# The size check of h in a graph-attention kernel: GpSimd multiplies and adds in place of ScalarE squares with an accumulator

## What was changed

The two operations of 128x512 float32 run on POOL for each pair of tiles: a product of `h` with itself into `met_h[:, 0]`, and its addition to a running sum in `met_h[:, 1]`. The four ACT squares of a batch go (32 in all), 128 operations on POOL come. The bound that the maximum is compared with is unchanged. `scrap_h` goes, `met_h` grows from 32 to 1024 columns and is set to zero once, and ACT's copy of h now also waits for the check of the batch before the last.

```diff
-        met_h = sb("met_h", [P, 4 * B])
+        met_h = sb("met_h", [P, 2, 2, D])
...
+            def most_h(g):
+                b, m = g // 4, g % 4
+                pool.wait_ge(hs_copied, g * 4 + 4)
+                if g == 0:
+                    pool.wait_ge(met_zeroed, 1)
+                for t in range(m * 4, m * 4 + 4, 2):
+                    pool.wait_ge(h_checked, 4 * g + t % 4)
+                    src = hs[:, b % 2, t:t + 2, 0:D]
+                    pool.tensor_tensor(met_h[:, 0, :, :], src, src, ALU.mult).then_inc(h_checked, 1)
+                    pool.wait_ge(h_checked, 4 * g + t % 4 + 1)
+                    pool.tensor_tensor(met_h[:, 1, :, :], met_h[:, 1, :, :], met_h[:, 0, :, :], ALU.add).then_inc(h_checked, 1)
...
@@ POOL, the loop over quads
                 if c == 1 and 0 <= k - 3 < U:
                     head_scale(k - 3)
+                if 2 <= n < 6:
+                    most_h(n - 2)
+                for t in turned_at(n, 6, 7):
+                    if t % 4 == 3:
+                        most_h(t // 4)
...
@@ ACT
                     act.wait_ge(lc_made, (b - 1) * 2)
+                    act.wait_ge(h_checked, (b - 1) * 16)
                 act.activation(hs[:, b % 2, m, :], hp[:, t % 2, 0:HL], ACT.Copy).then_inc(hs_copied, 1)
-
-            def square_h(g):
-                b, m = g // 4, g % 4
-                act.wait_ge(hs_copied, g * 4 + 4)
-                act.wait_ge(h_checked, g)
-                act.activation(scrap_h[:].rearrange("p (t d) -> p t d", t=4), hs[:, b % 2, m * 4:m * 4 + 4, 0:D],
-                               ACT.Square, accum_out=met_h[:, g:g + 1]).then_inc(h_checked, 1)
...
@@ ACT, the loop over quads
-                if 2 <= n < 6:
-                    square_h(n - 2)
...
-                for t in turned_at(n, 6, 7):
-                    if t % 4 == 3:
-                        square_h(t // 4)
...
@@ DVE, at the end and at the start
-                dve.wait_ge(h_checked, 4 * B)
+                dve.wait_ge(h_checked, 16 * B)
...
-                                   (2, met_h[:], ALU.max),
+                                   (2, met_h[:, 1, :, :].rearrange("p t d -> p (t d)"), ALU.max),
...
+            dve.memset(met_h[:], 0.0).then_inc(met_zeroed, 1)
```

More of the change, by code:

```diff
@@ L107, in main_path @@
         sq = sb("sq", [P, IT, E])
-        scrap_h = sb("scrap_h", [P, 4 * D], BF16)
         s_head = sb("s_head", [P, 2, IT])
@@ L155, in main_path @@
         m_zeroed = sem("m_zeroed")
+        met_zeroed = sem("met_zeroed")
         m_checked = sem("m_checked")
@@ L627, in check_all @@
                 dve.tensor_reduce(worst[:, 0:1], worst_adj[:], AX.X, ALU.max).then_inc(viol_step_dve, 1)
-                for i, met, op in ((1, met_exp[:, 0, :], ALU.max), (2, met_h[:], ALU.max),
+                for i, met, op in ((1, met_exp[:, 0, :], ALU.max), (2, met_h[:, 1, :, :].rearrange("p t d -> p (t d)"), ALU.max),
                                    (3, rden[:].rearrange("p k t -> p (k t)"), ALU.max), (5, met_exp[:, 1, :], ALU.min)):
```

## What the kernel has to compute

```python
# x (8, 2048, 256) f32, adj (8, 2048, 2048) of 0 and 1; H = 4 heads of E = 64
h = einsum('bnd,hde->bhne', x, W)
e_src = einsum('bhne,hte->bhtn', h, a_src)          # T = 5 types; adj has type 1 alone
e_dst = einsum('bhne,hte->bhtn', h, a_dst)
weight = leaky_relu(sum_t (adj == t + 1) * (e_src[t, i] + e_dst[t, j]), 0.01)
weight = where(adj == 0, -1e9, weight)
dst = softmax(weight) @ h + bias
out = layernorm_per_head(relu(dst) + h) * gamma + beta
result = layernorm(x + out)
```

## The kernel as it stood

| | |
|---|---|
| time, median of 3 runs | 1380.96 us (1372.05 to 1390.73) |
| time of the profiled execution, and its span | 1374.35 us, 1372.6 us |
| busy: PE, DVE, ACT, POOL | 1205.2, 1263.3, 1245.6, 392.3 us |
| share of the chain that ended last: PE, ACT, issue, DVE | 77%, 10%, 9%, 1% |
| PE matmuls of L771, all 32768 | 1091.7 us busy |
| ACT signs, L433, 1024 of 128x1024 | 1088.1 us busy, 1159 ns each |
| POOL TENSOR_SCALAR 128x8 of L344 and of L350 | 199 ns and 1368 ns each |
| POOL at L344, waiting for DVE's sums | 815.1 us |
| granted clock of PE, mean | 0.969 |

### Profiler output for the unedited kernel

The page is one execution under the profiler, slowest core; times in us unless marked ns, Lnnn a source line. Parts: engine busy times, 40 slices in busy tenths (PEclk is TensorE's granted clock), DMA queues, the critical chain, the costliest instruction groups (busy, mean ns, idle before and its releaser), DMA issues.

```text
span 1372.6 us, 72409 instructions
## 1 busy us (share of the span) xinstructions
PE 1205.2 (88%) x33312; PEld 1166.2 (85%) x33312; DVE 1263.3 (92%) x2267; ACT 1245.6 (91%) x1393; POOL 392.3 (29%) x325
## 2 busy tenths in 40 slices
PE   6699989989899898989999888998989899997970
PEld 4599988988899888989989888988989899897970
DVE  3788899999999899999999999999999999999965
ACT  2999999999999898999999998999999989999930
POOL 1002133142323323232332422332242233233322
PEclk9799999999999999999999999999999999999995
DMA  9733476574856647485655758557475855547341
GB/s 155 118 57 80 65 125 112 88 99 99 126 111 107 129 71 103 120 125 104 102 112 95 102 112 126 105 86 140 69 110 116 131 96 88 80 81 134 75 70 62
DMA packets 112260, 140.28 MB, mean 102 GB/s; under 512 B 5264, under 2 KB 102672, under 8 KB 111952
## 3 DMA queue, kind: packets, MB, share of 16 engines
q0 software_dynamic: 66032, 66.07, 43.0%
q1 hardware_dynamic: 44960, 67.84, 14.9%
q10 hardware_dynamic: 960, 1.70, 0.4%
HBM read 219.09 MB, written 17.17 MB: 172 GB/s over the span
## 4 chain that ended last, share of the span: by engine, by line
PE 77%; ACT 10%; issue 9%; DVE 1%; DMA 1%; POOL 0%; SPq 0%; DVEq 0%; ACTq 0%; POOLq 0%
PE acc L771 70%; ACT s L433 8%; PE hp L753 7%; ACT scrap_h L405 1%; DMA sbc<-scratch_rows 1%; ACT vh L442 1%; DMA wT<-in_wT 0%; DMA scratch_rows<-srow 0%; ACT hs L399 0%; DVE att L672 0%; PE hp L803 0%; POOL r_head L353 0%; DVE bn_row L643 0%; ACT sq L447 0%; PE acc L758 0%
## 5 line engine op out<-in xcount | busy, mean ns | idle before, releaser
L771 PEld LDWEIGHTS acc<-vh,gn 128*128 128x128 fp8e4 x32768 | 1079.5, 98 | 142.6 <-issue 124.9
L771 PE MATMUL acc<-vh,gn 128*128 128x65 f16 x32768 | 1091.7, 194 | 116.0 <-issue 97.9
L433 ACT ACTIVATE s<-sbc,nb 128x1024 int8<-128x1024 f32 x1024 | 1088.1, 1159 | 11.6 <-DMA sbc<-scratch_rows 6.9
L523 DVE TENSOR_TENSOR gn<-s,m 128x2048 uint16<-128x2048 uint16 x256 | 312.2, 1220 | 26.3 <-PE acc L771 16.1
L344 POOL TENSOR_SCALAR m_head<-s_head 128x8 f32<-128x8 f32 x64 | 12.8, 199 | 815.1 <-DVE s_head L589 815.1
L528 DVE TENSOR_SCALAR gn<-gn 128x2048 uint16<-128x2048 uint16 x256 | 181.7, 710 | 2.4
L353 POOL TENSOR_TENSOR r_head<-s_head,exponent 128x8 f32<-128x8 f32 x64 | 139.8, 2184 | 5.3
L753 PE MATMUL hp<-wa,xT 128*128 128x264 f32 x448 | 127.9, 408 | 6.1 <-issue 4.7
L665 DVE TENSOR_TENSOR vh<-v,vh 128x520 f16<-128x520 f32 x128 | 83.5, 694 | 16.6 <-ACT vh L442 16.6
L350 POOL TENSOR_SCALAR s_head<-s_head 128x8 f32<-128x8 f32 x64 | 87.6, 1368 | 27.2 <-DVE s_head L598 27.2
L658 DVE TENSOR_TENSOR v<-hb,er 128x520 f32<-128x520 f32 x128 | 83.9, 697 | 8.5
(11 more groups left out here) (60 smaller groups left out, 649.6 us busy)
## 6 DMA issues: line engine op xcount, KB each, us to landing
m<-in_adjT POOLq DMA_DIRECT2D x64, 512.0 KB, 13.2
sbc<-scratch_rows SPq DMA_DIRECT2D x64, 512.0 KB, 5.2
out<-att SPq DMA_DIRECT2D x16, 1024.0 KB, 5.4
att<-in_x POOLq DMA_DIRECT2D x15, 1024.0 KB, 10.2
att<-scratch_beta POOLq DMA_DIRECT2D x15, 1024.0 KB, 9.9
xT<-in_xT SPq DMA_DIRECT2D x56, 256.0 KB, 5.1
gn<-in_xT ACTq DMA_DIRECT2D x3, 512.0 KB, 4.8
m<-in_x SPq DMA_DIRECT2D x1, 1024.0 KB, 7.9
```

The costliest lines, as they stand in the source:

```text
L433: ins = act.activation(s8[:, n % S_SLOTS, j, :], sbc[:, k % SBC_SLOTS, :], ACT.Identity, bias=odd, scale=SIGN_SCALE)
L523: dve.tensor_tensor(u16(gn[:, n % GN_SLOTS, 0, :, :]), u16(s8[:, n % S_SLOTS, :, :]), u16(mask_of(n)), ALU.bitwise_and).then_inc(and_made, 1)
L771: ins = pe.matmul(out[:, f * E1:(f + 1) * E1], mask, vh[:, h, j, f, part, :], start=(j == 0 and it % 3 == 0 and f == 0 and part == 0), sto ...
```

## Forecast, written ahead of the run

The prediction took DVE to bound the kernel, with ACT and PE close behind: 1381 us plus 70 us of holds on DVE, less 10 us from ACT's relief and 10 us of DVE slack, gives about 1430 us, range 1370 to 1500.

## Timing with the edit

Run time went up by 5.3%.

The changed kernel takes 1454.9 us (median of 4 runs, 1450.2 to 1456.3) beside 1381.8 us of the kernel before in the same comparison (4 runs, 1372.1 to 1390.7): ratio 1.0529, 95% interval 1.0479 to 1.0579. It is slower by 73 us.

What follows compares the result with a forecast made beforehand.

Steps and rivals of the forecast that it cites:

- DVE has the least room, so taking 40 us off ACT brings 10 us at most: In the middle of the kernel, DVE's in-order program paces the quads; of ACT's 40 us, at most 10 reach the end.
- A POOL operation that gets in first holds DVE off: Where POOL's new operations meet DVE: each one that starts first holds DVE off for up to 1.1 us.
- For a whole instruction: Between POOL and DVE: one engine holds the other off for a whole instruction, up to 1.1 us for DVE.
- POOL takes about 1.1 us for one operation: Each of 128 POOL operations takes one to two of DVE's durations, about 1.1 us, so 140 us on POOL.
- About half of that, 70 us, reaches DVE: Of POOL's 140 us, about 70 reach DVE; some DVE operations have one input, or POOL is the one that waits.
- DVE's idle time absorbs 10 us: Slack in DVE takes 10 us off the loss that POOL's operations cause.
- The head means and scales come late by little: Behind blocks of four POOL operations: some 5 us delay each, mostly fitting into the quad or more before their use.
- The other side: POOL doesn't noticeably hold DVE off; waits between ACT, DVE and PE shrink 25 to 30 us: about 1352 us, chance 0.10.

## Afterwards

### Why the prediction was right, and where its sum was off

The kernel became slower by 73 us, from 1382 to 1455 (ratio 1.0529, 1.0479 to 1.0579). The main cause: nearly every one of the 128 new POOL operations, which read SBUF, holds off an operation of DVE, the engine with the least room, for about a microsecond. DVE's busy time grew by 122 us (1263.3 to 1385.3) with one instruction more; 41 us of that took the place of idle time (109 to 68 us), and 81 us landed in the span of the profiled executions.

- *DVE has the least room, so taking 40 us off ACT brings 10 us at most.* Right, though what left ACT was 31 us of busy time (1245.6 to 1214.8) and not 40: the durations of neighbouring ACT instructions overlap in the profile (four signs of 1137 ns each on average fill 4.27 us), so adding them up says too much. With ACT's squares taken out and nothing in their place the time went from 1375.4 to 1370.1 us, ratio 0.9972 (0.9937 to 1.0007). With the squares kept beside POOL's operations it was 1455.7 us, 0.8 us from the changed kernel: once DVE was 99% busy in the middle of the kernel, ACT's relief was worth nothing.
- *A POOL operation that gets in first holds DVE off, read from one pair of rows in which POOL waited for DVE.* Right in direction. Those rows show DVE holding off POOL; that POOL also holds off DVE was an assumption, for which the kernel before had a small sign (11 of 256 one-input DVE operations 0.3 to 0.5 us longer while POOL issued a DMA). In the changed kernel the longest mask operation of DVE is 2295 ns (1229 before) and the longest normalisation 1760 ns (693 before). With memsets in the places of POOL's operations, which write more and read nothing, those two stayed at 1227 and 693 ns and the time at 1386.9 us beside 1375.4, so it is not POOL's queue or the new waits. The Trainium skill says this in "SBUF — State Buffer", section "Who interferes with whom": a DVE instruction with two SBUF inputs contends with a GpSimd instruction that reads SBUF, "not with one that only writes it". The runs agree, but for two of the 64 TENSOR_TENSORs into `hb`, which took up to 1012 ns for 683 beside memsets.
- *For a whole instruction.* Wrong as a rule for DVE behind POOL. With POOL operations of one input and 1.49 us or more, the hold was at most 0.43 us; with two inputs it was about 0.85 us beside a product (a DVE operation of 0.68 us took 1.53) and 1.07 us beside a sum (one of 1.22 us took 2.29). The same page of the Trainium skill says in the section "SBUF: two separate sides" that whichever of the two starts first "gets the pair for the whole instruction"; in the run with one input DVE was held for less than a third of POOL's instruction (0.43 of 1.49 us), and the measurement decides.
- *POOL takes about 1.1 us for one operation.* Near: the shortest were 1.03 us (product) and 1.26 us (sum). The means, 1.46 and 1.58 us, include what POOL itself waited for DVE.
- *About half of that, 70 us, reaches DVE.* This is the term that was mis-sized. It was 122 us, 0.95 us for each operation. The prediction had two reasons for a half, and both failed. DVE operations with one input were to escape, but they made 44 us of the 122: the 16-bit TENSOR_SCALAR grew by 21 us (181.7 to 202.7), and three groups of small copies and scalars from 9.3 to 32.6 us. And POOL was to be the one that waits in part of the cases; the timeline shows the two engines in turns instead, in which each waits for the other. Beside one group of four POOL operations DVE ran three operations with two inputs and one 16-bit TENSOR_SCALAR, each was held, and 3.8 us were lost; over the whole kernel 133 DVE operations were held beside 128 of POOL.
- *DVE's idle time absorbs 10 us.* It absorbed 41 us, nearly all of it waits for PE, ACT and a DMA (before the masks 26.3 to 6.7 us, before `vh` 16.6 to 3.7, before the row statistics 9.3 to 1.1). Next to none of it is ACT's relief: with ACT's squares kept DVE's idle time was as short (1454.0 - 1384.5 = 69.5 us). This second miss, 31 us, offset more than half of the first, 52 us, which is why the forecast of 1430 lies only 25 us below the result. That closeness is in part luck. With POOL's operations at half width DVE's busy time grew by 54 us, its idle time fell by 36, and the time rose by only 15 us; with every POOL operation done twice, 96 us more busy time than in the changed kernel brought 98 us more span.
- *The head means and scales come late by little.* Right: DVE waited 5.4 us in all for POOL's scales before and 5.4 us after.
- *The other side: no hold, and 25 to 30 us gained from ACT.* Both halves failed: the hold is there, and the gain of ACT's relief alone was 5 us, with an interval that includes none.

### What to carry to other kernels

Before work is moved to GpSimd, look at what VectorE does at those moments: if it is nearly always busy with operations of two SBUF inputs, 16-bit TENSOR_SCALARs or small float32 copies and scalars, count the moved operation as VectorE time, about 0.95 us for 128x512 float32 with two inputs here. What idle time VectorE has may be taken off once; after that every held microsecond lands in the time. A group whose mean grew while its median stayed is held in some executions; its longest, and the timeline at that place, show by whom. Relief of an engine that is 97% busy can be worth next to nothing beside another that is as busy and sets the pace: here 31 us less on ScalarE brought 5 us, not clear of noise, and none once VectorE was at 99%.

### What the runs showed of the hardware

- How long POOL holds off a two-input DVE operation goes by what POOL reads, not by how long it runs: with 512 columns of one input at most 0.43 us (the operation lasts 1.49 us or more), of two inputs mostly about 0.85 us (product) and 1.07 us (sum), at the longest 1.29 us (the TENSOR_TENSOR into `vh`, 1983 ns for 693), with 256 columns of two inputs at most 0.54 us.
- A POOL memset of 128x1024 float32 (0.95 us) did not hold the mask or head operations of DVE, but held DVE's 16-bit TENSOR_SCALAR by up to 0.8 us, and small float32 copies and scalars of 32 and 64 columns as well (a COPY of 128x32, 182 ns, took up to 992).
- DVE operations with one input are held beside POOL operations of two inputs too: the 16-bit TENSOR_SCALAR took up to 1956 ns for 689, a TENSOR_SCALAR of 128x64 float32 up to 1293 for 217.
- On POOL, TENSOR_SCALAR of 128x512 float32 took at least 1.49 us, more than the product (1.03) and the sum (1.26) of the same size with two inputs.
